# Attention values: the two sequences' products issued together into two PSUM banks

**Profiler page.** How to read it: one execution, slowest core, us unless ns; L and a number is a source line. 1 busy time by engine, 2 the same in 40 slices (tenths; PEclk the granted TensorE clock), 3 DMA queues, 4 the chain that set the end, 5 groups by cost and what they waited for, 6 DMA issues and landing times.

```text
span 364.8 us, 5744 instructions; the slowest of 8 cores (360.4 to 364.8 us)
## 1 busy us (share of the span) xinstructions
PE 315.5 (86%) x2041; PEld 177.7 (49%) x2041; DVE 288.7 (79%) x513; ACT 136.8 (37%) x492; POOL 29.3 (8%) x23
## 2 busy tenths in 40 slices
PE   1308568998999999999999999996689999999896
PEld 0108555474465564664755656643333444445452
DVE  3899857899999999999999898798678576047441
ACT  2926172344455366274455564552322000002100
POOL 0258910000000000000000000000000000003000
PEclk9999759999999999999999999999696999999999
DMA  6993005999096193460740912805502991000011
GB/s 152 308 260 143 2 1 136 277 322 302 4 228 234 51 271 143 102 246 1 173 174 3 296 52 84 263 0 172 176 1 83 288 357 82 0 0 2 0 59 57
DMA packets 10620, 50.19 MB, mean 138 GB/s; under 512 B 1696, under 2 KB 2432, under 8 KB 8544
## 3 DMA queue, kind: packets, MB, share of 16 engines
q1 hardware_dynamic: 10336, 49.42, 44.0%
q10 hardware_dynamic: 256, 0.40, 0.7%
HBM read 48.77 MB, written 1.05 MB: 137 GB/s over the span
## 4 chain that ended last, share of the span: by engine, by line
PE 74%; DVE 16%; issue 3%; ACT 3%; DMA 2%; SPq 0%; DVEq 0%
PE bank L1003 15%; PE bank L673 12%; PE bank L674 11%; PE bank L675 11%; PE bank L764 5%; PE bank L752 2%; DVE group L596 2%; PE bank L710 2%; PE bank L708 2%; DMA ident_bf<-in_ident_bf 2%; PE bank L1038 1%; PE bank L1039 1%; PE bank L1040 1%; DVE base_parts L329 1%; PE bank L750 1%
## 5 line engine op out<-in xcount | busy, mean ns | idle before, releaser
L673 PE MATMUL bank<-group,x_high 128*128 128x256 bf16 (+1 forms) x256 | 84.9, 331 | 2.0 <-DVE x_low L486 1.1
L674 PE MATMUL bank<-group,x_high 128*128 128x256 f16 (+1 forms) x256 | 84.7, 331 | 0.0
L675 PE MATMUL bank<-group,x_low 128*128 128x256 bf16 (+1 forms) x256 | 84.6, 331 | 0.0
L1003 PE MATMUL bank<-group,oT 128*128 128x512 bf16 x208 | 53.5, 410 | 4.6 <-DVE work L875 4.6
L559 DVE TENSOR_TENSOR group<-group 128x1536 f16<-128x1536 f32 x28 | 55.9, 1995 | 0.0
L1003 PEld LDWEIGHTS bank<-group,oT 128*128 128x128 bf16 x208 | 20.5, 100 | 34.0 <-issue 6.2
L673 PEld LDWEIGHTS bank<-group,x_high 128*128 128x128 f16 x256 | 24.5, 96 | 24.1 <-issue 9.1
L596 DVE TENSOR_TENSOR group<-group 128x2048 f16<-128x2048 f32 x13 | 33.2, 2615 | 0.8 <-DMA group<-in_wo 0.8
L675 PEld LDWEIGHTS bank<-group,x_low 128*128 128x128 f16 x256 | 24.4, 95 | 18.9
L674 PEld LDWEIGHTS bank<-group,x_high 128*128 128x128 f16 x256 | 24.6, 96 | 15.1
L791 ACT ACTIVATE work<-bank,work 128x128 f32<-128x128 f32 x64 | 22.7, 373 | 20.9 <-issue 18.7
(11 more groups left out here) (186 smaller groups left out, 546.3 us busy)
## 6 DMA issues: line engine op xcount, KB each, us to landing
group<-in_wqkv SPq DMA_DIRECT2D x32, 768.0 KB, 12.9
group<-in_wo SPq DMA_DIRECT2D x13, 1024.0 KB, 11.2
base_parts<-in_base SPq DMA_DIRECT2D x8, 512.0 KB, 12.8
work<-in_wo SPq DMA_DIRECT2D x3, 1024.0 KB, 9.8
out_rows<-h_rows SPq DMA_DIRECT2D x4, 256.0 KB, 2.1
ag<-in_ag SPq DMA_DIRECT2D x1, 544.0 KB, 5.6
bias<-in_base_b SPq DMA_DIRECT2D x1, 512.0 KB, 14.3
lb<-in_lb SPq DMA_DIRECT2D x1, 512.0 KB, 11.0
```

Of the source, the lines that this page charges most:

```text
L673: mm(out, xh[:, c, tok], wv[0], start=(c == 0), stop=False, skip_group_check=True)
L674: mm(out, xh[:, c, tok], wv[1], start=False, stop=False, skip_group_check=True)
L675: last = mm(out, xl[:, c, tok], wv[0], start=False, stop=(c == KC - 1), skip_group_check=True)
L1003: last = nc.tensor.matmul(Y[t][y][:], m.oT[:, t, head, :], w, start=(head == 0 and part == 0), stop=(head == HEADS - 1 and part == 1))
```

**Old kernel.**

| what | value |
|---|---|
| time, median of 3 (lowest to highest) | 365.69 us (365.08 to 365.8) |
| the profiled execution: its time, its span on the slowest core | 366.62 us, 364.8 us |
| spans of the eight cores | 360.4 to 364.8 us |
| TensorE busy | 315.5 us, 86% |
| VectorE busy | 288.7 us, 79% |
| ScalarE busy | 136.8 us, 37% |
| GpSimd busy | 29.3 us, 8% |
| the chain that ended last | TensorE 74%, VectorE 16%, issue 3%, ScalarE 3% |

**Task.**

```python
h = tok(A_abslog, A_phase, x, 1024)          # tokens: (32, 64, 1024)
h = h + attn(layernorm(h), Wq, Wk, Wv, Wo)   # 32 heads, 8 key/value heads, head size 128
h = h + ffn(layernorm(h), ...)               # a base product and low-rank experts, top 2 of 8

# in attn, per head, 64 positions, one block:
k, v repeated for the 4 heads of a group; g = k
o_lin = gla_scan(softmax(q), softmax(k), v, log_sigmoid(g) / 16)   # decayed linear attention
p = softmax(mask(rope(q) @ rope(k).T / sqrt(128)))
o = (0.5 * (p @ v) + 0.5 * o_lin) @ Wo
```

**Patch.** The two products with the values are issued one after the other by one function `values`, without a semaphore between them, near the front of the step three later (after `kvB` in an even step, first in an odd one). The second writes to bank 4, which holds the transposes of the decayed queries (`TE`), so the products wait until the copies out of those transposes are done, and the next transposes wait until the product two steps back has been copied out. The copy is now one instruction for each sequence instead of one for each half of the positions. In the steps after the last one, a piece of the output projection stands after `pt` instead of after `v1`, and the output projection of the second tile, which uses bank 4, also waits for the last copy.

```diff
+V_LAG = 2
 WO_AHEAD = 4
 WO_TAIL = {(0, "kvB"): [(0, 0), (0, 1)], (0, "t"): [(1, 0)], (0, "pt"): [(1, 1)], (0, "s"): [(2, 0), (2, 1)],
-           (1, "v1"): [(3, 0)], (1, "pt"): [(3, 1)]}
+           (1, "pt"): [(3, 0), (3, 1)]}
...
-    OP = bank[7][:].rearrange("p (b h t) -> p b h t", b=2, h=GRP)
+    OP = [bank[i][:, 0:GRP * POS].rearrange("p (h t) -> p h t", h=GRP) for i in (7, 4)]
...
             positive(pe, qt_copied, 2 * n)
+            positive(pe, o_copied, n + 1 - V_LAG)
             positive(pe, kt_copied, n)
...
-        def values(n, p, b, done):
-            mm(OP[:, b].rearrange("p h t -> p (h t)"), V[own(b), (n // TILES) % 2, n % TILES, :], PT[own(b), p, :],
-               start=True, stop=True, skip_group_check=True).then_inc(done, 1)
-
-        def v_first(n, p):
+        def values(n, p):
+
             pe.wait_ge(pt_copied, n + 1)
+            pe.wait_ge(qt_copied, 2 * min(n + V_LAG, STEPS))
             positive(pe, o_copied, n)
-            values(n, p, 0, o_half)
-
-        def v_second(n, p):
-
-            pe.wait_ge(o_half, n + 1)
-            values(n, p, 1, o_done)
+            for b in range(2):
+                last = mm(OP[b].rearrange("p h t -> p (h t)"), V[own(b), (n // TILES) % 2, n % TILES, :], PT[own(b), p, :],
+                          start=True, stop=True, skip_group_check=True)
+            last.then_inc(o_done, 1)
...
-        run([("kvB", None), ("v1", 3), ("qa", 0), ("t", 1), ("q5", 0), ("pt", 2), ("q6", 0), ("qc", 0), ("s", 1), ("G", None), ("v0", 2)],
-            [("v1", 3), ("qa", 0), ("q5", 0), ("q6", 0), ("qc", 0), ("t", 1), ("pt", 2), ("kvA", None), ("s", 1), ("v0", 2)],
+        run([("kvB", None), ("v", 3), ("qa", 0), ("t", 1), ("q5", 0), ("pt", 2), ("q6", 0), ("qc", 0), ("s", 1), ("G", None)],
+            [("v", 3), ("qa", 0), ("q5", 0), ("q6", 0), ("qc", 0), ("t", 1), ("pt", 2), ("kvA", None), ("s", 1)],
...
-            for x in range(HH):
-
-                dst = m.oT[:, x, g * GRP:(g + 1) * GRP, 2 * t * HJ:2 * (t + 1) * HJ].rearrange("p h (b j) -> p b h j", b=2)
-                last = a(dst, OP[:, :, :, x * HJ:(x + 1) * HJ], ACT.Copy, scale=0.5)
+            for b in range(2):
+
+                dst = m.oT[:, :, g * GRP:(g + 1) * GRP, (2 * t + b) * HJ:(2 * t + b + 1) * HJ].rearrange("p x h j -> p h x j")
+                last = a(dst, OP[b].rearrange("p h (x j) -> p h x j", x=HH), ACT.Copy, scale=0.5)
...
                     pe.wait_ge(m.qt_copied, 2 * STEPS)
+                    pe.wait_ge(m.o_copied, STEPS)
                     pe.wait_ge(m.qt_low, STEPS)
```

More of the change, by code:

```diff
@@ L642, in attention_stage @@
         ("sc_done", "smax_ready", "sexp_done", "srs_ready", "p_ready"))
-    pt_done, pt_copied, o_half, o_done, o_copied = (sem(n) for n in ("pt_done", "pt_copied", "o_half", "o_done", "o_copied"))
+    pt_done, pt_copied, o_done, o_copied = (sem(n) for n in ("pt_done", "pt_copied", "o_done", "o_copied"))
     mask_ready = sem("mask_ready")
@@ L761, in p_transpose @@
             last.then_inc(pt_done, 1)
-        def values(n, p, b, done):
-            mm(OP[:, b].rearrange("p h t -> p (h t)"), V[own(b), (n // TILES) % 2, n % TILES, :], PT[own(b), p, :],
-               start=True, stop=True, skip_group_check=True).then_inc(done, 1)
-        def v_first(n, p):
+        def values(n, p):
             pe.wait_ge(pt_copied, n + 1)
+            pe.wait_ge(qt_copied, 2 * min(n + V_LAG, STEPS))
             positive(pe, o_copied, n)
-            values(n, p, 0, o_half)
-        def v_second(n, p):
-            pe.wait_ge(o_half, n + 1)
-            values(n, p, 1, o_done)
+            for b in range(2):
+                last = mm(OP[b].rearrange("p h t -> p (h t)"), V[own(b), (n // TILES) % 2, n % TILES, :], PT[own(b), p, :],
+                          start=True, stop=True, skip_group_check=True)
+            last.then_inc(o_done, 1)
         pe.wait_ge(m.consts_in, 48)
-        run([("kvB", None), ("v1", 3), ("qa", 0), ("t", 1), ("q5", 0), ("pt", 2), ("q6", 0), ("qc", 0), ("s", 1), ("G", None), ("v0", 2)],
-            [("v1", 3), ("qa", 0), ("q5", 0), ("q6", 0), ("qc", 0), ("t", 1), ("pt", 2), ("kvA", None), ("s", 1), ("v0", 2)],
+        run([("kvB", None), ("v", 3), ("qa", 0), ("t", 1), ("q5", 0), ("pt", 2), ("q6", 0), ("qc", 0), ("s", 1), ("G", None)],
+            [("v", 3), ("qa", 0), ("q5", 0), ("q6", 0), ("qc", 0), ("t", 1), ("pt", 2), ("kvA", None), ("s", 1)],
             {"kvA": kv_first, "kvB": kv_second, "qa": q_first, "G": cumulate, "q5": q_fifth, "q6": q_sixth, "qc": q_last, "t": transposes,
-             "s": scores, "pt": p_transpose, "v0": v_first, "v1": v_second}, beside)
+             "s": scores, "pt": p_transpose, "v": values}, beside)
     def scalar(act, beside):
```

**Outcome.** The edit cost 0.64% of the run time.

The changed kernel takes 367.93 us (367.39 to 368.62), the kernel before 365.69 us: a ratio of 1.0064, with an interval of 1.0048 to 1.008. It is slower. Some executions run in a slower state, with a lower granted clock on the cores of a die and times of 371 to 401 us; all times and ratios here leave them out. The profiled execution took 368.11 us, with a span of 366.3 us on its slowest core.

A forecast was written before the change was run, and what follows sets the result against it. The prediction took TensorE as the nearer bound, with VectorE taking over once TensorE's 10.4 us were saved. Window gains of 0.7, 0.5, 1.0 and 1.3 us sum to 3.5 us, giving 362.2 us, range 358.6 to 364.9.

The forecast's parts named there:

- The two products overlap in two banks, about 0.65 us a step: Attention steps: the two sequences' products run at once in different banks, about 0.65 us less TensorE per step, 10.4 for 16.
- VectorE takes over as the bound and keeps most of the saving: Attention steps: VectorE becomes the bound, so a two-step window gains at most 1.3 us and no more than VectorE idles.
- What gets through is 3.5 us: Sum over the attention windows: 0.7 us up to 180 us, then 0.5, 1.0 and 1.3, together 3.5 us.
- The transposes wait 0.1 to 0.2 us for the copy after even steps: Transposes after even steps: TensorE may wait 0.1 to 0.2 us for the copy, which comes out of the saving.
- The last steps count as nothing, since TensorE waits for VectorE there anyway: Last attention steps: no gain or loss counted, because TensorE waits for VectorE there anyway.
- The way in which it could be slower: no overlap, and the wait on the copy, 366.9 us: Products do not overlap, and the copy wait costs 0.15 us in eight even steps: 366.9 us; chance of slower 0.07.

**Why the prediction was wrong: the last steps were counted as nothing.**

The forecast was 362.2 us, 3.5 us faster; the change made the kernel 0.6% slower, 367.93 against 365.69 us. The main cause is in the last three of the attention's steps. The change moves a piece of the output projection behind the last transposes of the probabilities and lets these transposes, and then the projection of the second tile, wait for copies out of the newly shared bank. TensorE then idles 3.5 to 3.8 us ahead of the last transposes, its clock falls to the half level on all eight cores, and what follows runs at half pace. With the piece alone put back the ratio to the kernel before is 0.9943 instead of 1.0064; with the second product of the last three steps in a third bank, so that the waits on the copies go, it is 0.9928; with twelve useless matmuls in the idle stretch 0.9944.

Point by point:

- **The two products overlap in two banks, about 0.65 us a step.** Right. A pair takes 0.63 us instead of 1.38 us back to back in one bank. The Trainium skill, "TensorEngine Tiling (Array Packing)", section "Restrictions and Gotchas", says that different row tiles cannot access the same PSUM bank at the same time; the trace agrees: 1.38 us in one bank, 0.63 us in two.
- **VectorE takes over as the bound and keeps most of the saving.** Right in kind, but it didn't have to take over: up to about 200 us it already set the pace. There two steps took 24.90 us, and 24.58 us with part of VectorE's work left out; so TensorE was not the nearer bound that the prediction took it for. The change took them from 24.90 to 24.85 us up to there, and from 24.57 to 23.82 us behind it; with VectorE's work cut in both kernels it took them from 24.58 to 23.56 us. TensorE now waits 1 us for VectorE in every second step.
- **What gets through is 3.5 us.** Too large by more than half: the steps gave 1.0 to 1.2 us, by core. On core 5 the lead of the changed kernel over the kernel before grew from 0.44 us at the first step's scores to 1.68 us at the scores of the last step but one, 0.2 us of it up to 200 us. VectorE's idle time before was counted as room that can be filled to more than half. But VectorE waits about as long as before for copies and scores (11.0 to 12.8 us from 88 to 280 us, by core; before, 11.6 to 12.4 us from 88 to 276 us), so most of this time was no room.
- **The transposes wait 0.1 to 0.2 us for the copy after even steps.** Right where the queries' projection stands between the products and the transposes: six waits came to 1.0 us on one core, and the first transpose starts 0.36 us after the copy's end (183.34 and 183.70), as it does in the last steps (259.73 and 260.09). In the first step behind the loop there is no such projection, so the wait there is 1.06 us. The chain copy, then transposes, had been read in one step in the middle and not in the last ones.
- **The last steps count as nothing, since TensorE waits for VectorE there anyway.** This is the step that failed, as it turned a gain into a loss. From a lead of 1.7 us core 5 went to 2.8 us behind, 4.5 us in three steps. By the rows of this core 1.1 us go to the wait on the copy ahead of the transposes, 0.8 us to the wait on the last copy, 0.9 us to the moved piece and 2.4 us to the half level of the clock (6.06 us from the last transposes to the projection of the second tile, and 3.68 us in the kernel with the added matmuls, whose clock stayed up); the quicker last products give 0.7 us back. A wait that is there anyway is where work can be had for nothing: the kernel before did four matmuls (1.08 us) in it. Moved behind the wait, they lie on the path; and the wait, now 3.6 us, takes the clock down, so that the eight matmuls and the last products behind it take 4.8 us instead of 2.7 at the full level. The wait grew from 1.9 to 3.6 us not by the piece alone: the quicker products, too, bring TensorE to it 0.7 us earlier. Why VectorE comes so late there stands in its order of work: it makes low parts of the weights for 5.1 us ahead of the mask of the last scores. Another order was not tried. The forecast weighed neither the moved piece nor the granted clock, though the profile's page of the kernel before showed two slices of the span at 0.6.
- **The way in which it could be slower: no overlap, and the wait on the copy, 366.9 us.** The kernel did get slower, but not in this way: the overlap was there.

The waits on the copies cost more than their own length, too: with them taken away one core's span was 3.7 us shorter, and the waits themselves are 1.9 us. There TensorE is back at the full level 5.2 us after the long wait ahead of the last three steps (255.80 to 260.96), where the changed kernel took 8.4 us on the same core (255.99 to 264.38). That the wait is what keeps the clock down longer isn't shown, as the kernel before, without such a wait, took 7.3 us (257.68 to 264.97). The two parts do not add up: undoing either recovers 4 to 5 us of the slowest core, and with both undone a single execution took 361.86 us, without an interval.

A time is that of the slowest of eight cores. The kernel before lost to the same fall of the clock on three cores (363.7 to 364.8 us, where the others had 360.4 to 361.8), the changed kernel on all eight. So the edits come out ahead of the kernel before partly for this reason, and not by the overlap alone: with the piece put back no core fell there in the profiled execution.

**What to carry to other kernels.**

When two engines are both nearly full and a change saves work on one of them, find out first which of them sets the pace, stage by stage. A kernel with the other engine's work lightened shows it; the sum of idle times doesn't. Walk a change through the first and last rounds of a pipeline by themselves: work that stood between two instructions in the loop is missing there, and new waits show at full length. Work that fills a wait should stay ahead of it. An idle stretch of TensorE costs its own length and also what then runs at the half level behind it, and the slowest core counts.

**What the runs showed of the hardware that was not expected.**

A wait of 3.5 to 3.8 us ahead of the last transposes was followed by the half level of the clock, 1.2 GHz instead of 2.4, on every core of the changed kernel and of the one with the third bank; on core 5 of the changed kernel eight matmuls of 512 columns took 3.62 us instead of 1.97. The Trainium skill, "TensorE: Matmul & The Clock Gate", section "What's actually happening", has the clock at either of two levels, by how busy TensorE has been; the trace agrees.

Among shorter waits the length did not decide it. In the kernel before, the clock of three cores fell after waits of 1.86 to 1.91 us, and that of a fourth with 1.87 us did not. With the piece put back no core's clock fell after 2.1 to 2.8 us, and with the waits on the copies gone as well all eight fell after 2.6 to 2.8 us. What decides it stays open.

Twelve matmuls whose result nobody reads, added in such a wait, were worth 3.9 us on the slowest core.
